# Storing batch 0's mid rows in two halves, earlier in the transfer queue

**Profiler page.** One profiled execution on the slowest core, in us unless ns is written; L12 is line 12 of the kernel. 1 busy time (PEld: TensorE's weight loads), 2 busy tenths in 40 slices (PEclk: granted clock), 3 DMA queues, 4 the chain that ended last, 5 costly groups with the idle time before them and its releaser, 6 DMA issues.

```text
span 583.0 us, 10164 instructions
## 1 busy us (share of the span) xinstructions
PE 512.4 (88%) x2770; PEld 312.0 (54%) x2770; DVE 379.9 (65%) x1083; ACT 305.7 (52%) x755; POOL 251.6 (43%) x428
## 2 busy tenths in 40 slices
PE   1999789899899899999798699899888868999991
PEld 1556344445445445545445363453442758999990
DVE  7351678678688578778478557887842346555652
ACT  2723146736737636737634743475672444666650
POOL 7343046345255245354245114556620016777441
PEclk9975589999999899999999988999978779999996
DMA  5059925817707807618606520468251001153113
GB/s 170 19 133 293 310 58 136 206 23 173 191 6 172 196 2 179 139 22 193 155 10 153 128 53 3 109 138 327 59 152 40 1 15 37 57 157 123 51 52 121
DMA packets 43446, 66.52 MB, mean 114 GB/s; under 512 B 14912, under 2 KB 27456, under 8 KB 43168
## 3 DMA queue, kind: packets, MB, share of 16 engines
q1 hardware_dynamic: 40384, 60.59, 40.2%
q0 software_dynamic: 2496, 5.15, 2.7%
q10 hardware_dynamic: 512, 0.13, 0.1%
HBM read 26.10 MB, written 16.99 MB: 74 GB/s over the span
## 4 chain that ended last, share of the span: by engine, by line
PE 63%; DVE 14%; DMA 7%; issue 6%; SPq 4%; ACT 4%; POOL 1%; ACTq 0%; DVEq 0%; POOLq 0%
PE bank L1407 12%; PE bank L1442 11%; PE bank L1428 9%; PE bank L1335 5%; PE bank L1647 5%; DVE m L1016 4%; DMA stack<-mrow 3%; DVE bank L1021 3%; PE bank L1639 3%; SPq L443 2%; PE bank L1339 2%; ACT probs L791 2%; PE bank L1626 1%; DMA stack<-content 1%; PE bank L1632 1%
## 5 line engine op out<-in xcount | busy, mean ns | idle before, releaser
L791 ACT ACTIVATE probs<-bank 128x512 f32<-128x512 f32 (+3 forms) x384 | 171.6, 491 | 144.8 <-PE bank L1428 142.3
L1407 PE MATMUL bank<-stack 120*128 120x512 f32 (+2 forms) x384 | 152.3, 406 | 16.7 <-DVE m L1021 8.1
L1428 PE MATMUL bank<-stack 121*128 121x512 f32 (+2 forms) x384 | 153.0, 429 | 7.5 <-DMA stack<-mrow 4.7
L680 POOL TENSOR_SCALAR_AFFINE_SELECT probs<-probs 128x128 f32<-128x128 f32 x256 | 73.6, 300 | 142.7 <-ACT probs L791 140.3
L1407 PEld LDWEIGHTS bank<-stack 120*128 120x128 f32 x384 | 74.9, 196 | 100.7 <-DVE m L1021 40.3
L1016 DVE TENSOR_REDUCE m<-bank 128x1 f32<-128x512 f32 x128 | 88.0, 688 | 20.6 <-PE bank L1407 19.9
L1428 PEld LDWEIGHTS bank<-stack 121*128 121x128 f32 x384 | 72.1, 196 | 53.6 <-ACT probs L791 31.3
L1021 DVE CUSTOM_DVE_ANT_0 bank<-bank,mask 128x128 f32<-128x128 f32 (+3 forms) x128 | 62.4, 506 | 34.7 <-PE bank L1407 33.9
L1442 PE MATMUL bank<-probs,vals 128*9 128x512 f32 (+3 forms) x768 | 83.7, 515 | 0.1
L1021 DVE CUSTOM_DVE_ANT_0 bank<-bank,mask,m 128x128 f32<-128x128 f32 (+3 forms) x128 | 71.0, 555 | 14.8 <-PE bank L1407 6.3
L1261 DVE TENSOR_TENSOR hid<-bank,sg 128x352 f32<-128x352 f32 x46 | 24.1, 523 | 34.9 <-ACT sg L908 33.2
(11 more groups left out here) (173 smaller groups left out, 725.5 us busy)
## 6 DMA issues: line engine op xcount, KB each, us to landing
stack<-rot_kh SPq DMA_DIRECT2D x64, 128.0 KB, 2.4
stack<-rot_qh SPq DMA_DIRECT2D x64, 128.0 KB, 2.4
stack<-content SPq DMA_DIRECT2D x16, 384.0 KB
stack<-rot_kl SPq DMA_DIRECT2D x32, 128.0 KB, 2.4
content<-probs SPq DMA_DIRECT2D x8, 512.0 KB, 5.4
stack<-rot_ql SPq DMA_DIRECT2D x32, 128.0 KB, 2.5
gu_in<-gate_up SPq DMA_DIRECT2D x8, 352.0 KB, 6.0
slot_x<-empty SPq DMA_DIRECT2D x4, 520.0 KB, 4.4
```

The costliest lines, as they stand in the source:

```text
L680: pool.affine_select(out=tri_p, in_=tri_p, compare_op=ALU.is_ge, fill=0.0, base=0, pattern=[[1, P]], channel_multiplier=-1).then_inc(maske ...
L791: act.activation(probs[c][:, j, p_off(c, kt):p_off(c, kt) + width], ST[(before(c, j) + kt) % len(ST)][:, at:at + width], ACT.Exp, scale=SC ...
L1407: pe.matmul(MX[n % len(MX)][:, 0:width], qs[p][0:QK, j, q0:q0 + P], ks[p][0:QK, j, k0:k0 + width], start=True, stop=True).then_inc(mx_done, 1)
L1428: pe.matmul(ST[n % len(ST)][:, 0:width], ks[p][0:QK + 1, j, P * kt:P * kt + P], qs[p][0:QK + 1, j, q0:q0 + width], start=True, stop=True). ...
```

**Starting point.**

| | before |
|---|---|
| median of 3 runs | 581.44 us |
| the profiled execution's own time | 584.87 us |
| its span | 583.0 us |
| granted TensorE clock over the span | 0.918 |
| TensorE (PE) busy | 512.4 us, 88% |
| VectorE (DVE) busy | 379.9 us, 65% |
| ScalarE (ACT) busy | 305.7 us, 52% |
| GpSimd (POOL) busy | 251.6 us, 43% |
| chain that ended last | PE 63%, DVE 14%, DMA 7%, issue 6%, SPq 4%, ACT 4% |

**Task.**

```python
x = x + _L0_attn_ref(_layernorm(x, axis=-1), W_kv, g_kv, W_kdec, W_vdec, W_q, W_qdec, W_krope, W_qrope, W_o)
x = x + _L0_ffn_ref(_layernorm(x, axis=-1), router_w, gate_w, up_w, down_w)

# attention, per batch: 16 heads, 8 content and 32 rotary features each
scores = jnp.einsum('bhqd,bhkd->bhqk', q, k) * scale
attn = jax.nn.softmax(jnp.where(causal[None, None], scores, -jnp.inf), axis=-1)
out = jnp.einsum('bhqk,bhkd->bhqd', attn, v)          # then @ W_o

# experts
probs = jax.nn.softmax((x @ router_w.T).astype(jnp.float32), axis=-1)
top_w, top_idx = jax.lax.top_k(probs, 2)
y = jnp.einsum('tei,ehi,te->th', jax.nn.silu(g) * u, down_w, w_te)
```

**Modification.** The one store of 1024 rows behind everything that item 7 of unit 5 issues becomes two stores of 512 rows each. The first stands ahead of the rotary transfers `n = 5` in item 5 and waits for the first addition of VectorE (`y1_ok`), the second ahead of the rotary transfers `n = 6` and waits for the second addition. Each half has a semaphore of its own, and VectorE's norm of a half waits only for that half's store.

```diff
-        y1_st = sem("y1_st")
+        y1_st = [sem(f"y1_st{c}") for c in range(NC)]
...
                     for h in range(2):
+                        if (u, s) == (G + 1, 5):
+
+                            sp.wait_ge(y1_ok, h + 1)
+                            sp.dma_start(y1_d[:, KT * h:KT * h + KT, :], x1[0][:, KT * h:KT * h + KT, :]).then_inc(y1_st[h], 16)
                         n = 2 * s + h - 5
                         if 0 <= n < 2 * HG and not last:
                             wait(sp, st_done, PER_UNIT * u + before(s // HG, s % HG) + h * WORK[s // HG] // 2)
...
-                    if (u, s) == (G + 1, 7):
-                        sp.wait_ge(y1_ok, NC)
-                        sp.dma_start(y1_d, x1[0]).then_inc(y1_st, 16)
...
             sp.wait_ge(pv_done, QUADS * UNITS)
-            sp.wait_ge(y1_st, 16)
+            for c in range(NC):
+                sp.wait_ge(y1_st[c], 16)
             sp.dma_start(y1_a[:, :, :], y1_d).then_inc(ld_y1, 16)
...
                 for t in range(KT * c, KT * c + KT):
                     if b == 0:
-                        dve.wait_ge(y1_st, 16)
+                        dve.wait_ge(y1_st[c], 16)
```

**Forecast.** The prediction took the kernel as bound by TensorE, fed by VectorE emptying its maxima banks. TensorE's 3.44 us stall, perhaps 0.3 less, plus 1 us of clock made 4.1 us off 581.44: 577.3 us, range 574.8 to 580.0.

**After the run.** Run time went down by 1.2%.

| | before | after |
|---|---|---|
| median | 582.22 us (6 runs, 579.21 to 584.54) | 575.23 us (6 runs, 573.54 to 576.75) |
| ratio after / before | | 0.9884, 95% interval 0.9846 to 0.9922 |
| span of the profiled execution | 583.0 us | 573.4 us |
| granted TensorE clock over the span | 0.918 | 0.922 |

The kernel became 1.2% faster: 6.8 us of 582.2, with an interval of 4.5 to 9.0 us. The two spans differ by more (9.6 us) than the kernels do, and the difference of the spans must not be taken for the gain.

The account below looks back on a forecast made before the run.

Parts of the forecast that it names:

- Which wait would vanish: At the norm of the mid rows: VectorE's 4.93 us idle and TensorE's following 3.44 us idle should both vanish.
- When the halves would land: In the store queue: issued near 319.44 to 321.43 and 323.3, landing near 323 and 327, before the norm at about 328.5.
- What the added issue would cost: One more issue of 0.6 us ahead of the rotary transfers n = 6, priced at nothing.
- What ScalarE would take back: At TensorE's removed stall: perhaps 0.3 us less than 3.44 us regained, since ScalarE is behind with its exponentials.
- What the clock would give: TensorE's 11 us after the stall: clock 1.0 instead of 0.72 would return up to 2.7 us; 1 us counted.
- The sum: Whole kernel: together 4.1 us off 581.44 us gives 577.3 us, 0.7% faster.
- within 1%: Whole kernel: a time within 1% of the kernel before, given a chance of 0.77.
- The way to the other side: Next unit's late rotary parts or later TensorE throttling: gain lost plus 1 to 2 us, 583 us; over 1% slower 0.03.

**Why the prediction was right, with one term too small.**

**The main cause.** The kernel before stored the mid rows of batch 0 (the rows ahead of the second norm) as the last of a line of transfers. VectorE writes its norm over the same rows, so it stood idle for 4.93 us until the store had landed. The store had been issued only 6.8 us after its data were complete (329.73 against 322.96). While VectorE stood, it did not empty TensorE's maxima banks, so TensorE stood still for 3.44 us, and its clock then ran at half speed. Issued earlier, the store lands before VectorE comes to the norm, and all of this is gone. It was shown from both sides; each ratio is to the kernel before as it ran in the same rounds. With both halves put back at the old place, the kernel took 579.56 us against 580.5 us, ratio 1.0003 (0.9956 to 1.0051). With the halves left early but a 512-byte store at the old place to wait for, it took 583.31 us against 583.3 us, ratio 1.004 (0.9989 to 1.0091), though VectorE's wait was then longer, 8.93 us. With 512 KB of traffic at the old place that nobody waits for, the ratio stayed at 0.9884 (0.9824 to 0.9944). With no late store at all, but VectorE kept busy for 4.83 us ahead of the norm, one profile shows the same chain: TensorE stood for 3.10 us, its clock went to half, and the stage from the second residual addition to the small logits matmuls took 25.06 us, against 25.53 us in the kernel before and 19.83 us in the kernel after. The timed runs of that kernel scatter too much to say what it costs.

**Which wait would vanish: right.** The prediction said that VectorE's 4.93 us and TensorE's 3.44 us would both go. In the profile of the kernel after, neither is there, and the chunk that TensorE had stood for starts without any wait.

**When the halves would land: right, on the late side.** It forecast about 3.6 us from issue to landing, the whole store's; the halves took 2.8 to 3.2 us. The second was there at 324.1 us, and the norm began at 325.95.

**What the added issue would cost: right.** It was priced at nothing. In the stage from the second residual addition to the logits the kernel after has no wait of TensorE for rotary parts, and with one early store in place of two the stage is no shorter (19.85 us against 19.83).

**What ScalarE would take back: right, and small.** The prediction took 0.3 us off the 3.44 us, because ScalarE was behind with its exponentials. TensorE's idle time in that stage fell by 3.26 us against the first profile of the kernel before (6.07 to 2.81 us) and by 3.43 us against the second (6.24 to 2.81), where the stalls were 3.44 and 3.40 us. So between nothing and 0.2 us was taken back; that ScalarE did it is not shown.

**What the clock would give: the term that was mis-sized.** The prediction worked out a bound of 2.7 us from the 0.72 clock behind the stall, and counted 1 us of it, since the fall need not come from this stall alone. That share was the guess, and it was too small. The fall goes with the stall every time: in the six profiles in which TensorE stood still there (for 2.45 to 7.43 us, whatever it waited for), its clock goes to 0.50 during the stall or within a microsecond behind it, and in the two profiles without such a stall it stays at 1.00. A shorter wait of TensorE, 1.27 to 1.29 us some microseconds ahead, is in all eight profiles, so it does not bring the fall by itself. In one of the six the stall was made by VectorE's own work alone, with no transfer in it. Beyond the stall itself the two profiles of the kernel before lost 2.26 and 2.01 us, and with VectorE merely kept busy for 4.8 us it was 2.13 us. Behind the two shorter stalls it was less: 1.71 us behind one of 2.55 us and 0.97 us behind one of 2.45 us. For the kernel before, that makes about 2.1 us where 1 us was counted. TensorE's busy time in the stage says the same in another way: it was 19.46 and 19.00 us in the two profiles of the kernel before and 17.02 us in the kernel after, 2.44 and 1.98 us less. The Trainium skill, page "TensorE: Matmul & The Clock Gate", section "What's actually happening", says that the throttled state is the default and that activity releases it. The traces agree with that: 0.50 for some microseconds of full work behind the stall, then 1.00.

**The sum.** The stall of 3.44 us and 2.1 us of clock make 5.5 us in the stage, by the profiles 5.41 to 5.70 us, where the prediction had 4.1 us. The timed gain of 6.8 us has an interval of 4.5 to 9.0 us, which holds 5.5 us. The measured 575.23 us lies in the range of 574.8 to 580.0 near its lower end, on the side to which the clock term pulls. That it lies inside is in part luck: the forecast started from 581.44 us, the median of three executions, so its range allowed a gain of at most 6.6 us, while the median of six is 582.22 us and the difference of the medians 7.0 us. The gain came out a little over 1%, which had been given a chance of 0.20; within 1% had been held likelier. The 5.4 to 5.7 us found in the stage are 0.9 to 1.0%.

**The way to the other side: did not happen.** The way by which the gain could have been lost was late rotary parts for the next unit, or a later throttling of the denser work. Neither shows: from the logits to the transpose of the choices the kernel after takes 17.55 us, as the second profile of the kernel before does.

**What the division did: nothing that can be measured.** One undivided store, issued early, gave 572.37 us against 583.3 us, ratio 0.9833 (0.9772 to 0.9893), and a stage of 19.85 us against 19.83.

**What stays open.** Whether the late store also cost time by delaying the row-maxima transfer: one profile with 512 KB of late traffic shows 2.45 us of stall by it and a stage 3.42 us longer than in the kernel after, but the timed ratio is that of the change. In the kernel before, VectorE's wait would have covered such a delay. And 1.1 to 1.4 us of the measured gain (6.8 less 5.4 to 5.7) were not found in a place; they are within the error of the timing.

**What to carry to other kernels.**

Issue a store whose completion frees a buffer as soon as its data are there and where its queue is otherwise idle, and look at the time between "data complete" and "issued": here it was 6.8 us, of which nothing had to be. One early store was as good as two halves. When a stall of TensorE is removed, count the half-speed matmuls behind it as part of its price: here 3.4 us of stall cost 5.4 to 5.7 us.

**What the runs showed of the hardware that was not expected.**

- A store of 4 bytes from each of 128 partitions, 512 bytes in all, took 6.9 us from issue to landing, while the undivided store of 512 KB took 3.6 us in the kernel before and a store of 512 KB at the place of the small one took 5.6 us. The small transfer was no cheap signal here. Whether its small pieces or the transfers just ahead of it made it slow is not shown.
- A store of 512 KB issued 0.5 us ahead of a 2 KB transfer from another engine's queue went with a wait of TensorE for that small transfer of 2.45 us. In the kernel after, without this store, TensorE does not wait there.
- A second fall of the clock, from 350.5 us, 0.9 us behind 16 small logits matmuls in the first profile of the kernel before, worth 1.62 us, is in none of the seven other profiles, although the same matmuls run ahead of it in all: a difference of two single profiles can hold such a piece.
